# A graph-attention tile's inner passes split as two halves and one single pass in place of three thirds

## What was changed

With `held` passes in a tile, `held - 2` are inner. Before, the three loops took floor((held - 2) / 3), floor((held - 1) / 3) and the rest, floor(held / 3). Now they take floor((held - 3) / 2), floor((held - 2) / 2) and one. A tile of 5 passes has 1, 1, 1 both ways; 6 passes: 1, 1, 2 becomes 1, 2, 1; 7: 1, 2, 2 becomes 2, 2, 1; 8: 2, 2, 2 becomes 2, 3, 1; 9: 2, 2, 3 becomes 3, 3, 1. The number of loops, of passes and of all other instructions stays; `after(1)` and `after(2)` come later in the tile, `after(3)` stands where it stood, ahead of the last pass.

```diff
-THIRD = 21846
...
             for j in range(2):
-                dve_v.tensor_scalar(ismall[0:NT, 6 + j:7 + j], held, float(j - 2), float(THIRD), ALU.add, ALU.mult)
-            dve.drain()
-            dve_v.tensor_scalar(ismall[0:NT, 6:8], ismall[0:NT, 6:8], 16, None, ALU.logical_shift_right)
+                dve_v.tensor_scalar(ismall[0:NT, 6 + j:7 + j], held, float(j - 3), None, ALU.add)
+            dve.drain()
+            dve_v.tensor_scalar(ismall[0:NT, 6:8], ismall[0:NT, 6:8], 1, None, ALU.logical_shift_right)
```

## The computation

```python
def _gat_layer(x, W, al, ar, b, src, dst, apply_act):
    h = (x @ W).reshape(N_NODES, HEADS, HEAD_DIM)
    el = jnp.einsum('nhd,hd->nh', h, al)
    er = jnp.einsum('nhd,hd->nh', h, ar)
    e = jax.nn.leaky_relu(el[src] + er[dst], negative_slope=NEG_SLOPE_ATTN)
    m = jax.ops.segment_max(e, dst, num_segments=N_NODES)
    ex = jnp.exp(e - m[dst])
    s = jax.ops.segment_sum(ex, dst, num_segments=N_NODES)
    a = ex / s[dst]
    msg = h[src] * a[:, :, None]
    out = jax.ops.segment_sum(msg, dst, num_segments=N_NODES)
    ...
# three of these; linear attention (q, k, v, context) on the same input; then
for e in range(E):
    h = jax.nn.gelu(jnp.einsum('bsd,dh->bsh', xn, W1[e]) + b1[e], approximate=False)
    y_e = jnp.einsum('bsh,hd->bsd', h, W2[e]) + b2[e]
    y = y + y_e * w_full[..., e, None]
```

## Where the time went without the edit

| | before |
|---|---|
| median of 3 runs | 9369.12 us (9366.01 to 9393.26) |
| profiled execution | 9386.73 us |
| its span | 9385.1 us |
| TensorE busy | 6086.5 us, 65% |
| VectorE busy | 4610.6 us, 49% |
| GpSimd busy | 4507.8 us, 48% |
| ScalarE busy | 1585.5 us, 17% |
| mean granted TensorE clock | 0.795 |

### One profiled run, no edit

The page is one execution under the profiler, slowest core; times in us unless marked ns, Lnnn a source line. Parts: engine busy times, 40 slices in busy tenths (PEclk is TensorE's granted clock), DMA queues, the critical chain, the costliest instruction groups (busy, mean ns, idle before and its releaser), DMA issues.

```text
span 9385.1 us, 145969 instructions
## 1 busy us (share of the span) xinstructions
PE 6086.5 (65%) x35030; PEld 4748.5 (51%) x35031; DVE 4610.6 (49%) x11211; ACT 1585.5 (17%) x4669; POOL 4507.8 (48%) x4739
## 2 busy tenths in 40 slices
PE   4555566666666455555555555445677788889999
PEld 2333444444444334444444444333556677778888
DVE  5444444444454444444444444445555555555554
ACT  2000000000001000000000000000123344445555
POOL 1555555545544455555554444366555444443332
PEclk8667777777777667777777777766899999999999
DMA  5333333333333333333333333333333332222221
GB/s 190 111 106 103 106 104 102 103 102 107 102 102 95 95 108 106 104 103 103 98 101 93 93 91 93 81 113 113 101 98 93 93 90 78 79 78 75 78 70 45
DMA packets 386097, 916.19 MB, mean 98 GB/s; under 512 B 130561, under 2 KB 192777, under 8 KB 385930
## 3 DMA queue, kind: packets, MB, share of 16 engines
q0 software_dynamic: 227904, 681.63, 26.5%
q1 hardware_dynamic: 115530, 194.09, 6.5%
q10 hardware_dynamic: 42624, 40.02, 1.3%
HBM read 871.89 MB, written 43.49 MB: 98 GB/s over the span
## 4 chain that ended last, share of the span: by engine, by line
PE 36%; another core or an unknown queue 22%; issue 17%; DVE 10%; DVEq 10%; ACT 2%; ACTq 1%; DMA 1%; POOL 0%; SPq 0%; POOLq 0%
PE bank L1451 22%; PE bank L1376 5%; PE bank L1365 5%; DVEq L254 3%; DVE sel L1127 3%; DVE selT L1089 2%; PE bank L1419 1%; DVE lg L1107 1%; DVEq L1127 1%; ACT region L501 1%; ACT L501 1%; DVEq L1107 1%; ACTq L254 1%; DVEq L1187 1%
## 5 line engine op out<-in xcount | busy, mean ns | idle before, releaser
L411 POOL DMA_INDIRECT gat<-table,meta x4716 | 4494.5, 953 | 4727.4 <-DVE sel L1127 1517.3
L1451 PE MATMUL bank<-msg,sel 128*128 x10560 | 3659.5, 500 | 1832.6 <-DVE sel L1127 1160.6
L1451 PEld LDWEIGHTS bank<-msg,sel 128*128 128x128 f32 x10560 | 2421.1, 243 | 2464.3 <-issue 2020.2
L1117 DVE SCALAR_TENSOR_TENSOR msg<-bank,gat 128x1056 f32 x1320 | 1659.0, 1257 | 361.2 <-ACT bank L544 177.2
L1127 DVE TENSOR_TENSOR sel<-iota_t,meta 128x256 f32<-128x256 f32 x2640 | 1040.2, 420 | 1205.8 <-remote 693.3
L544 ACT ACTIVATE bank<-lg 128x32 f32<-128x32 f32 x1320 | 263.0, 199 | 6391.1 <-DVE lg L1111 5408.9
L1419 PE MATMUL bank<-uvb,selT 128*128 (+1 forms) x10584 | 432.1, 173 | 1086.9 <-DVE selT L1089 775.7
L1419 PEld LDWEIGHTS bank<-uvb,selT 128*128 128x128 bf16 x10584 | 407.1, 101 | 1379.8 <-DVE selT L1089 759.5
L1107 DVE TENSOR_TENSOR lg<-gat,bank 128x64 f32<-128x64 f32 x880 | 193.6, 220 | 1489.6 <-remote 1148.2
L1365 PE MATMUL bank<-xT,w 128*128 128x128 f32 x6272 | 805.4, 283 | 67.4 <-issue 66.6
L1365 PEld LDWEIGHTS bank<-xT,w 128*128 128x128 f32 x6272 | 787.7, 199 | 97.9 <-issue 81.6
(11 more groups left out here) (215 smaller groups left out, 2603.3 us busy)
## 6 DMA issues: line engine op xcount, KB each, us to landing
dstb<-dst_lists SPq DMA_DIRECT2D x297, 512.0 KB
gat<-table,meta POOLq DMA_INDIRECT x4716
table<-hrow ACTq DMA_DIRECT2D x98, 140.0 KB
w<-in_W SPq DMA_DIRECT2D x2, 4096.0 KB
table<-hrow SPq DMA_DIRECT2D x49, 140.0 KB, 1.8
region<-xnT_d ACTq DMA_DIRECT2D x50, 128.0 KB
region<-qT_d ACTq DMA_DIRECT2D x50, 128.0 KB
res<-in_x SPq DMA_DIRECT2D x1, 6272.0 KB, 25.9
```

What stands on the lines that cost most here:

```text
L411: pool.indirect_dma_start(gat[:, r, c, :], None, table[l], bass.IndirectOffsetOnAxis(meta[:, m, c, 0:1].bitcast(U32), 0)).then_inc(s_done, 16)
L1117: dve_v.scalar_tensor_tensor(msg[:, bass.ds(n % 2, 1), :, :].rearrange("p a c (h d) -> p (a c) h d", h=H), ex_p.unsqueeze(3).to_broadcast( ...
L1451: last = pe.matmul(acc[:, 0:MSG], sel[:, c, :], msg[:, bass.ds(m % 2, 1), c, :].rearrange("p a m -> p (a m)"), start=opens and c == 0, sto ...
```

## Measured

Run time went up by 1.3%.

The changed kernel takes 9506.99 us (median of 10 runs, 9473.1 to 9537.11), the one before 9387.7 us in the same series (10 runs, 9366.01 to 9409.3): ratio 1.0127, 95% interval 1.0108 to 1.0146. It is slower by 1.3%, outside the range of the prediction. The profiled execution has a span of 9490.1 us, 105 us more than before.

The account below looks back on a forecast made before the run. The prediction took a chain through all engines to bound passes in layers 0 and 1, and a full TensorE the last layer's second half. It summed +25 - 20 + 5 = +10 us on 9369 to 9379 us, range 9300 to 9460.

Parts of the forecast that it names:

- in the last layer's second half TensorE is full, so the order is nearly free: Last layer's second half: TensorE is busy 833 of 885 us at clock 0.98, so the order costs nearly nothing.
- the longer tiles cost 5 us: Last layer's earlier, longer tiles: blocks close together hide less work in the idle of plain passes, 5 us more, an estimate.
- The key and value step of layer 0: Layer 0, ScalarE's copy after the key and value matmuls: 0 to 2 us a tile, 0.5 likeliest, 25 us at most.
- The gain in the middle layer: Layers 0 and 1, tiles of 6 to 9 passes: row copies and linear attention steps wait less, 20 us back.
- The strongest case for slower: Each tile's start: bunched blocks delay the gather's restart, 0.5 us in 3 x 49 tiles, 74 us, giving 9453; slower 0.32.

## Afterwards

### Why the prediction was wrong

**The main cause.** The change is slower by 1.27% (9506.99 for 9387.7 us), and 93 of the profile's 105 us lie in the last layer. The loss has two halves, and two runs show that they add up: with only the six-pass tiles changed the kernel took 9454.0 us (ratio to before 1.0065), with only those put back 9451.4 us (1.0071).

The first half is in the last layer's 12 tiles of six passes, +43.6 us. There an inner pass with no expert work directly behind it (a plain pass) moved forward: the new order puts two passes ahead of the second block of expert work in place of one. VectorE ends its part of three passes in 10 us, GpSimd answers with 12 gathers in a row, and TensorE stalls for mostly 2 to 6 us (it starts single matmuls of one group 0.7 to 3 us apart, and waits for no semaphore) and then works partly at the lower clock. TensorE's idle time in and around the blocks went from 7 to 52 us and its busy time from 522 to 538 us. Ten of the twelve tiles have such a stall and lost 4.1 us on average; none had one before. That the stalls come from the gathers is made likely, not shown. With pauses on GpSimd between the gathers, and TensorE's order as it was, stall time in the last layer fell from 159 to 37 us, and the six tiles where the pauses lay well took 46.5 us in place of 50.6 (47.5 before the change). But in the other six tiles the pauses cost more than the stalls had, both kernels got slower with them, and an attempt to break the runs of gathers without a cost didn't break them.

The second half is in the tiles of seven and more passes, and it is mostly not stalls. With the six-pass tiles put back, the last layer still took 52 us more than before with only 13 us more of stall time. In the nine tiles of 10 to 19 passes, which lost 32.7 us, 25 us are longer waits of TensorE ahead of the selection products, the four short matmuls of each pass that give the edges their destination's logits (from 16 to 41 us; in the changed kernel 26 of them for VectorE). No run changed these waits alone, so this part is read from the traces. What makes up the 20 us of the tiles of seven to nine passes is open.

**The step that failed: in the last layer's second half TensorE is full, so the order is nearly free, and the longer tiles cost 5 us.** The prediction took 833 of 885 us busy as proof that nothing but TensorE's own work counts in the second half of the last layer, and put the order at nothing there. The six-pass tiles, all from 8047 us on, lost 43.6 us. A full engine has little slack in which to hide a stall that comes from outside its own queue. The kernel before had the same stalls, 25 in the last layer and 111 us, nearly all in tiles of seven and more passes, and its timeline showed one in a five-pass tile: single matmuls of the message product 2 to 3 us apart, then eight in 3.57 us where they take 1.89 at full clock:

```profile
8613.82 0.38 PE L1451 MATMUL bank<-msg,sel 128*128 x1 [0.52 <-issue]
8615.95 0.38 PE L1451 MATMUL bank<-msg,sel 128*128 x1 [1.76 <-issue]
...
8622.28 3.57 PE L1376 MATMUL bank<-w,region 128*128 128x256 f32 x8 [0.81 <-issue]
```

The prediction didn't ask what that was. For the longer tiles it named the mechanism, blocks that stand close together hide less work in the idle of plain passes, and that agrees with the waits above; but it gave them 5 us, an estimate without a row, and the tiles of 7 to 19 passes lost 52.5 us.

**The key and value step of layer 0.** The prediction said that ScalarE's copy of the keys and values, now one pass behind their matmuls, would wait more, but cost only about 0.5 us a tile for the slack ahead of the next logits. The mechanism was right. ScalarE's idle time ahead of that copy, from the waits of layer 0, changed kernel:

```profile
ACT region L589 <- remote: 170.8, 24, 13.9
...
ACT region L589 <- PE bank L1504: 56.2, 13, 5.8
...
ACT region L589 <- issue: 28.1, 7, 5.4
```

That is 255 us, where before the same view gives 24 us (14.1 and 10.2). Yet the next exponential came later than its own logits by 8.5 us in sum, and by 1.3 us before: 0.15 us a tile. The other waits of layer 0 weren't followed. In the profiles of the runs with the old order, layer 0 takes 2823 to 2855 us (four kernels) and 2862 to 2887 us with the new one (five kernels), so it gave some 17 to 30 us to the loss. The prediction's 25 us is of that size by luck, as the wait that it stood for gave only some 7 us (and "at most" was no bound: with its own 2 us a tile it would be 98). What makes the rest is open: the kernels with only the six-pass tiles changed, and with only those put back, both took 2866 to 2867 us.

**The gain in the middle layer.** The prediction counted 20 us back over the first two layers, as row copies and the linear attention's steps have longer to finish. Layer 1 took 2912 to 2924 us with the old order (four kernels) and 2898 to 2913 us with the new one: about 14 us back, near the size that was meant, though in one layer and not in two. That it came from those waits wasn't tested.

**The strongest case for slower.** It was put on the gather's restart at each tile's start, 0.5 us a tile and 74 us in all. GpSimd's wait for that restart in the last layer did grow, from 598 to 868 us, but the rows were not late: VectorE's idle time ahead of the addition that needs the gathered rows was 122 us before and 118 us after. With rows of a quarter of the bytes in the last layer the new order lost as much, 86 us over the old one in that layer.

**A reading that was wrong after the result.** The stalls stood 12 to 17 us behind the jump back of TensorE's second loop, tile after tile, and this looked like a wait for code. The Trainium skill (Runtime: NRT & Kernel Launch, section Instruction fetch mechanics) says that a taken branch whose target lies outside the two pages that are held makes the engine wait for a fetch. These stalls are something else: with that jump taken away, the last pass of the loop standing as straight code, they stayed where they were (51.09 for 50.91 us in six-pass tiles, ratio 1.0142), and the page of the changed kernel counts 15 packets on one instruction queue and 24 on the other in the whole run, as before, far fewer than one for each tile. The distance to the jump was as much a distance to the end of the plain pass, where a run of gathers starts too.

### What to carry to other kernels

When two orders of the same work are compared, look at what each makes the other engines do in the same microseconds: here an earlier plain pass released three buffers in 10 us, and the run of gathers that followed lay over a dense stretch of TensorE. In the stage of a full engine there is little idle time to hide a stall, so look in its timeline for single matmuls that stand microseconds apart before calling its order free. And group tiles by their length before averaging: ten tiles that the change didn't touch and twelve that lost 3.6 us on average told where to look. The same holds for an experiment's average: with pauses on GpSimd the two orders differed by only 18 us, and in the six-pass tiles the small difference was the sum of six in which the new order was faster and six in which it was slower.

### What the runs showed of the hardware

- Long runs of GpSimd's indirect gathers of 128 rows, one every 1.25 us, go together with stalls of TensorE where it works densely, most of them 10.6 to 13.5 us after the first gather. It isn't every run: 29 of the 64 runs of 12 to 15 in the changed kernel's last layer have a stall, and with a pause after every eight gathers 21 short ones were left (37 us in place of 159). In one six-pass tile VectorE and ScalarE show no work in the 5 us of the stall and GpSimd goes on, one gather every 1.25 us; register instructions of SyncE take about 0.70 us each (at 8816.12 and 8817.52 us). TensorE's starts stand about 0.7 us or a multiple of it apart in most stalls. In that tile the last gather ended at 8818.8 us, and TensorE's matmuls came close together again from 8821.07 us.
- The bytes aren't it: 66 words of a row in place of 280 (34 for 85 GB/s in the last layer) left 40 stalls where there were 34. The number of gathers and rows and GpSimd's time were the same in that run, so which of these it is stays open. The Trainium skill (DMA: Bandwidth & Descriptors, section Terms) says that GpSimd's descriptors are written to rings in SBUF, one for each piece to be moved; the narrow rows agree with a cost by number and not by size, but no run here looks at the rings.
- Layers 0 and 1 have such runs of gathers as well (29 and 53 of 12 to 15 before) and hardly a stall. By the same count there are 14 and 0, all 14 at the key and value matmuls of 128x512, whose starts stand 0.85 us apart as a rule. TensorE has gaps there (583 busy us of 1000 from 2500 us).
- The granted clock was 1.00 up to the stall, 0.80 in the 5 us with 1.02 us of work and 0.81 over the 13 us behind it: the stall costs once more through slow matmuls (15 in 3.38 us, 16 in 1.95 us at full clock).
